# Row maximum as the bias of 32 small exponentials, for the second half of each attention strip

### Which function is being tuned?

```python
attn = jnp.einsum('bhct,bhcs->bhts', q, k) * DK ** (-0.5)
attn = attn + bias[None]
attn = attn.reshape(B, NW, NH, L, L) + _ATTN_MASK[None, :, None]
attn = jax.nn.softmax(attn, axis=-1).reshape(B * NW, NH, L, L)
out = jnp.einsum('bhts,bhcs->bhct', attn, v)
```

### What does the change do?

For half g = 1 of a strip VectorE no longer subtracts the row maxima from the 2048 columns. It negates the 32 maxima of each partition in place, and ScalarE computes the exponential of each of the 32 blocks of 64 columns with an instruction of its own, whose bias is that block's negated maximum. Half 0 is as before.

```diff
@@ scores(g), VectorE @@
                 own.step(e.tensor_reduce(row_max[:, g], prob[g][:, :, :, :], AX, ALU.max))
                 own.settle()
+                if g:
+                    e.tensor_scalar(row_max[:, g], row_max[:, g], -1.0, None, ALU.mult).then_inc(centered, 1)
+                    return
                 pr = prob[g][:, :, :, :].rearrange("p w h s -> p (w h) s")
                 e.tensor_tensor(pr, pr, row_max[:, g].rearrange("p w h -> p (w h)").unsqueeze(2)
                                 .broadcast_to([P, 32, L]), ALU.subtract).then_inc(centered, 1)
@@ exponentials(g), ScalarE @@
                 e.wait_ge(centered, t * 2 + g + 1 + OPEN)
+                if g:
+                    for w in range(8):
+                        for h in range(NH // 2):
+                            a = e.activation(prob[g][:, w, h, :], prob[g][:, w, h, :], ACT.Exp,
+                                             bias=row_max[:, g, w, h:h + 1])
+                    a.then_inc(exp_ready, 1)
+                    return
                 e.activation(prob[g][:, :, :, :], prob[g][:, :, :, :], ACT.Exp).then_inc(exp_ready, 1)
```

### What did one profiled run look like?

One profiled execution on the slowest core, in us unless ns is written; L12 is line 12 of the kernel. 1 busy time (PEld: TensorE's weight loads), 2 busy tenths in 40 slices (PEclk: granted clock), 3 DMA queues, 4 the chain that ended last, 5 costly groups with the idle time before them and its releaser, 6 DMA issues.

```text
span 7901.0 us, 55501 instructions
## 1 busy us (share of the span) xinstructions
PE 2606.9 (33%) x17554; PEld 1646.5 (21%) x17554; DVE 3353.6 (42%) x4140; ACT 2129.3 (27%) x3636; POOL 4730.4 (60%) x4944
## 2 busy tenths in 40 slices
PE   4668877776112122221212122221212121210012
PEld 3445544444111111111111111111111111110011
DVE  8997888887232242323322242322111111211267
ACT  2445555553111111111111111111111111110068
POOL 1111111112777777777777777777777777777674
PEclk8889998888556566565656566665656565655555
DMA  1001111001122222222222222221111111111168
GB/s 55 29 29 32 35 32 35 27 29 63 42 54 75 54 62 68 69 60 57 73 54 75 54 58 72 67 62 33 42 31 42 31 42 31 37 33 22 43 217 281
DMA packets 282175, 454.88 MB, mean 58 GB/s; under 512 B 120509, under 2 KB 201629, under 8 KB 259741
## 3 DMA queue, kind: packets, MB, share of 16 engines
q1 hardware_dynamic: 134358, 395.59, 13.7%
q0 software_dynamic: 147648, 56.99, 7.2%
HBM read 231.34 MB, written 220.90 MB: 57 GB/s over the span
## 4 chain that ended last, share of the span: by engine, by line
POOL 54%; issue 18%; DVE 2%; DMA 1%; ACT 1%; POOLq 0%; SPq 0%; PE 0%; ACTq 0%; DVEq 0%
POOL gath L1309 52%; ACT yo L1570 1%; DMA yo<-y_dram 1%; POOL got L1580 1%; DVE yo L1530 0%; DVE fin L1520 0%; POOL idx L1297 0%; SPq L1868 0%; POOL first L1719 0%; DVE sc L1460 0%; DVE s L1458 0%; DMA out<-fin 0%; DVE key_b L580 0%; POOLq L1297 0%; DVE sc L1470 0%
## 5 line engine op out<-in xcount | busy, mean ns | idle before, releaser
L1309 POOL DMA_INDIRECT gath<-node_rows,idx x4352 | 4157.5, 955 | 1316.9 <-issue 1316.1
L1265 PE MATMUL bank<-xm,w_s 128*128 128x512 f32 x1024 | 621.7, 756 | 3870.7 <-ACT scratch_i L1283 3857.3
L1221 DVE TENSOR_TENSOR adst_in<-bank,gath 128x256 f32<-128x256 f32 x68 | 53.4, 786 | 3004.8 <-DMA gath<-node_rows,idx 3004.8
L1286 ACT ACTIVATE bank<-diff 128x256 f32<-128x256 f32 x68 | 26.3, 387 | 4008.1 <-DVE diff L1238 4008.1
L1265 PEld LDWEIGHTS bank<-xm,w_s 128*128 128x128 f32 x1024 | 220.8, 240 | 4225.7 <-ACT scratch_i L1283 4112.9
L1051 POOL TENSOR_TENSOR scratch_i<-xc,dst_f 128x480 f32<-128x480 f32 x64 | 97.5, 1523 | 1201.3 <-ACT dst_f L968 1201.3
L1208 DVE TENSOR_TENSOR scratch_i<-bank,b_s 128x512 f32<-128x512 f32 x256 | 175.1, 690 | 954.1 <-PE bank L1273 556.4
L1273 PE MATMUL bank<-w_s,scratch_i 128*128 128x128 f32 x4096 | 520.7, 291 | 147.8 <-DVE scratch_i L1208 93.1
L1273 PEld LDWEIGHTS bank<-w_s,scratch_i 128*128 128x128 f32 x4096 | 505.0, 206 | 204.3 <-issue 107.4
L1283 ACT ACTIVATE scratch_i<-bank,b_s 128x512 f32<-128x512 f32 x512 | 344.9, 686 | 248.9 <-PE bank L1265 248.2
L1062 POOL TENSOR_TENSOR x<-xc,dst_f 128x512 f32<-128x512 f32 x64 | 134.2, 2117 | 375.4 <-ACT dst_f L968 375.4
(11 more groups left out here) (213 smaller groups left out, 5371.1 us busy)
## 6 DMA issues: line engine op xcount, KB each, us to landing
gath<-node_rows,idx POOLq DMA_INDIRECT x4352
y_dram<-scratch_i SPq DMA_DIRECT2D x64, 1024.0 KB, 3.9
yo<-y_dram SPq DMA_DIRECT2D x64, 1024.0 KB, 7.2
edge_rows<-rows SPq DMA_DIRECT2D x68, 768.0 KB, 3.3
line<-moved SPq DMA_DIRECT2D x21, 2048.0 KB, 7.0
moved<-line SPq DMA_DIRECT2D x20, 2048.0 KB
scratch_i<-in_x SPq DMA_DIRECT2D x64, 256.0 KB, 2.7
x_dram<-x SPq DMA_DIRECT2D x64, 256.0 KB, 2.1
```

The source lines that it names most:

```text
L1265: e.matmul(bank[:, k % 2, :], w1_s[:, k // 2, P * (k % 2):P * (k % 2) + P], xm[par][:, :], start=True, stop=True).then_inc(up_full, 1)
L1309: e.indirect_dma_start(gath[par][:, j, :], None, node_rows, bass.IndirectOffsetOnAxis(ap=idx[par][:, j:j + 1].bitcast(U32), axis=0)).then_ ...
```

### How long did it take before?

| | |
|---|---|
| time, median of 3 (lowest to highest) | 7899.23 us (7898.27 to 7905.93) |
| the profiled execution's time / its span | 7903.2 us / 7901.0 us |
| granted TensorE clock, mean over the span | 0.661 |
| VectorE busy, 200 to 400 us | 194.73 of 200 us |
| VectorE busy, 800 to 1200 us | 336.90 of 400 us |
| ScalarE busy, 200 to 400 us | 95.05 of 200 us |
| ScalarE busy, 800 to 1200 us | 233.22 of 400 us |
| L639, the subtraction, mean of one (128 x 2048) | 2292 ns |
| L975, the exponential, mean of one (128 x 2048) | 1914 ns |

### Did it help?

Run time went up by 0.94%.

| | before | after |
|---|---|---|
| time, median of 4 each | 7898.75 us | 7975.51 us (7968.32 to 7977.04) |
| ratio, with its 95% interval | | 1.0094 (1.0076 to 1.0111) |
| span of the profiled execution | 7901.0 us | 7972.9 us |
| VectorE / ScalarE busy, whole span | 3353.6 / 2129.3 us | 3290.0 / 2309.1 us |
| granted TensorE clock, 560 to 1900 us | 0.89 | 0.85 |

The kernel is 76.8 us slower. All of it arises in the attention stage: the first gather of GpSimd begins at 2018.9 us instead of 1946.7 us, 72.2 us later, and the spans of the two profiled executions differ by 71.9 us. The kernel before took 7903.2 us in its profiled execution, 4.5 us above its median; that is most of what lies between 71.9 and 76.8 us.

The account below looks back on a forecast made before the run. In attention, VectorE was taken as busiest, alternating with a nearly as long TensorE and ScalarE chain. 55 us lost in the cycles, less 15 us in the first strips and 5 us in the cycles, made +35 us: 7934 us, range 7885 to 7990.

Parts of the forecast that it names:

- the sum over the rounds: Attention stage: 55 us lost in eight cycles, less 15 us in the first strips and some 5 us in the cycles: +35 us.
- ScalarE's overrun: Behind half 1's exponential: new work overruns gaps by 2.7, 4.0 and 1.4 us; 6.9 us per three rounds, 55 us in all.
- a gain of 5 us on VectorE: In the eight cycles of three rounds, VectorE's saved time was to give back some 5 us.
- The cost of 32 small exponentials: ScalarE, half 1: 32 exponentials of 64 columns at an estimated 0.24 us, about 7.7 us, 5.8 us more than before.
- The first rounds: First seven or so strips: VectorE hardly idles, so 2.1 us are given back in each, 15 us.
- VectorE's 2.1 us helps little in the cycles: Cycle rounds: VectorE idles 13.24 us after its subtraction in the second type, and meets a later ScalarE in the others.
- The 0.4 us: Behind half 1's exponential: banks that TensorE fills meanwhile were to give some 0.4 us back each time.
- The rival that the prediction named: All 32 strips: VectorE sets the pace, ScalarE's slack swallows the rest; 67 us gained, 7832 us; chance of faster 0.14.

Follow-up runs that it names:

- the first filling: Changed kernel plus, from round 8 on, unused 128x512 float32 matmuls, 6 or 3 at the exponentials' wait and 4 ahead of the channel means: 7960.89 us, ratio 1.0071.

### Why the direction was right and the size was half of what was measured

The forecast was 7934 us, 35 us slower, in a range of 7885 to 7990 us; the kernel took 7975.51 us, 77 us slower. The step that failed is the sum over the rounds: it had no term for TensorE's clock, took ScalarE's overrun too small by 12 us, and counted a gain of 5 us on VectorE that did not come. Times "by the marks" are distances from one start of half 1's exponential to the next, from round 8 on, where rounds repeat in threes because the sorted keys are turned in one and turned back in the next.

**The main cause.** ScalarE takes the exponential of half 1 in 7.74 us instead of 1.92 us, and in its order this work stands in front of the copies on which TensorE's next attention, or the turn of the keys, depends. The 1.8 to 4.4 us that ScalarE had free there before are used up, and the rest delays the whole chain of rounds: 67 us by the marks, enlarged by 21 us where TensorE then runs more of its matmuls at its lower clock, and less 16 us gained before round 8. With this part alone, the subtraction kept on VectorE, the kernel took 7993.53 us, 86 us more than the kernel before beside it.

**The cost of 32 small exponentials: right.** The prediction took 0.30 us for a dense 128-column operation with a per-row operand, took off 64 columns and said 7.7 us for 32. Measured: 7.74 us. The Trainium skill (ScalarE: Activation LUTs, What ACT_TABLE_LOAD costs) gives 280 ns + 0.833 ns a column for such an instruction with a per-row bias, and an overlap of 93 ns with its neighbour. By these figures an estimate for 64 columns is 333 ns alone and 240 ns in a sequence; the trace agrees, with 341 and 242 ns.

**The first rounds: right.** VectorE hardly idles there, and the prediction gave back 2.1 us in each of the first seven strips, 15 us. The changed kernel was 15.7 us ahead at round 8.

**"VectorE's 2.1 us helps little in the cycles": right in this kernel, and not because VectorE's time is worthless.** The prediction still counted about 5 us for it in the rounds from 8 on; it was nothing. With ScalarE slowed, three rounds cost 10.8 us more than before with the subtraction and 11.2 us without. But with the subtraction removed and ScalarE left alone, the kernel was 57 us faster, 40 us of it in these same rounds. The overrun of ScalarE annuls that gain. At each turn of the keys TensorE waited up to 5.2 us for VectorE before the change; after it, up to 3.1 us for VectorE and then up to 5.4 us for ScalarE, so the 2.1 us are spent waiting for the other engine. The prediction's argument, 13 us idle behind the subtraction, told only of the one kind of round of three in which the saving has no value; for the others it named the later ScalarE, and that held.

**The overrun: the term that was sized a little too small.** Three gaps were read from one cycle (3.10, 1.75 and 4.38 us), so that ScalarE's 5.8 us of new work overran them by 2.7, 4.0 and 1.4 us, 8.1 us for three rounds. The prediction then gave 0.4 us back each time for banks that TensorE fills meanwhile, which left 6.9 us, 55 us in all. The gaps were read well: over 23 intervals the delay of ScalarE's next copy was 2.7, 4.4 and 1.4 us on average, 67 us in all. The 0.4 us did not appear. Two banks were indeed filled, and two copies ran at once in 1.07 us, but the next mark came later, not earlier, than the copies' delay alone would put it. Only with TensorE's waits filled in both kernels did the changed one regain 9 us behind the copies, 0.4 us an interval; whether this comes from the filled banks is not shown.

**The clock of TensorE: the term that was missing.** The sum ended at ScalarE's next copy; from there on every step was taken to last as long as before. It did not: another 21 us arose later in the rounds. After the transposes TensorE now waits up to 5.17 us for ScalarE, and runs on at the lower of its two levels, 1.2 instead of 2.4 GHz, for longer. These lines are from the timeline of TensorE in the changed kernel, and, below them, from the kernel before:

```profile
1137.56 1.18 PE L806 MATMUL bank<-pt,vb 128*64 128x64 f32 x16 [5.17 <-ACT pt L941]
1138.66 1.12 PE L784 MATMUL bank<-cst,prob 128*128 128x128 f32 x4
1139.71 1.18 PE L806 MATMUL bank<-pt,vb 128*64 128x64 f32 x16
1140.82 1.12 PE L784 MATMUL bank<-cst,prob 128*128 128x128 f32 x4
1141.86 1.03 PE L806 MATMUL bank<-pt,vb 128*64 128x64 f32 x16
...
1144.41 0.69 PE L806 MATMUL bank<-pt,vb 128*64 128x64 f32 x16
```

```profile
1114.91 1.18 PE L803 MATMUL bank<-pt,vb 128*64 128x64 f32 x16
1116.02 1.12 PE L781 MATMUL bank<-cst,prob 128*128 128x128 f32 x4
1117.07 1.09 PE L803 MATMUL bank<-pt,vb 128*64 128x64 f32 x16
1118.09 0.65 PE L781 MATMUL bank<-cst,prob 128*128 128x128 f32 x4
1118.68 0.73 PE L803 MATMUL bank<-pt,vb 128*64 128x64 f32 x16
```

The same sixteen matmuls take 1.18 us at the lower level and 0.73 us at the higher one; in this round the kernel before reached the higher one by the third group of sixteen, the changed kernel only with the fourth and last. A second place is the channel means, two matmuls that mostly come after a wait of 2.64 us in both kernels. In the changed kernel 14 of 23 took 3.1 to 3.8 us, in the kernel before 14 of 23 took 1.98 us; the means are 3.0 and 2.5 us, which makes 11 of the 21 us. The Trainium skill (TensorE: Matmul & The Clock Gate, HAM oscillation) describes a loop whose waits send the clock down again and again, so that each new batch of matmuls starts at half rate. The trace agrees in part: the granted clock is 0.85 from 560 to 1900 us against 0.89 before the change, but some of the means, 4 of 23 in the changed kernel, ran at the full rate after their wait.

That it is the clock and not the waits themselves was tested by filling the idle time with matmuls whose results nobody uses. The changed kernel fell from 1.0094 to 1.0037 times the kernel before, the kernel before with its own filling only to 0.9978. So of the 77 us between them about 30 us (77 less 47, with an uncertainty of some 20 us) vanish when both run at a mean clock of 0.91. By the marks 25 us vanish, and they do so behind ScalarE's copies: there the changed kernel lost 21 us without filling and regained 9 us with it, while the copies themselves came 5 us later.

By the marks the terms add up: 67 us of overrun and 21 us behind it, less the 16 us gained before, are 72 us, and the first gather began 72.2 us later. The prediction had 55, nothing, and 15 and 5 us.

**The rival that the prediction named**, VectorE setting the pace in all 32 strips and ScalarE's slack swallowing the rest (7832 us, 67 us faster), failed at the second half: the slack was too small in every interval from round 8 on. The size of the gain was nearly right, if not its reason, since VectorE idles in the later rounds: with the subtraction removed and ScalarE left alone, 57 of the 67 us were gained.

### What carries over to other kernels?

When work grows on an engine, read not its busy share (ScalarE stood at about 58% from 800 to 1200 us) but the idle time directly behind the grown instruction in the engine's order, for each kind of round, over all rounds. Moving work between two engines that feed the same point is not a sum of two separate measurements (here +86 and -57 us apart, +77 us together): where the longer branch decides, the saving on the other may vanish entirely. And where a new wait falls on TensorE, ask what the matmuls that follow would cost at the lower clock.

### What did the runs show of the hardware that was not expected?

- Useless matmuls made both kernels faster: 17 us (kernel before) and 45 us (changed kernel), with TensorE's granted clock from 560 to 1900 us at 0.91 instead of 0.89 and 0.85.
- A wait of 2.6 to 2.8 us ahead of the channel means is followed by either level of the clock, for the same two matmuls: 1.98 us or up to 3.78 us in the kernel before, 1.98 us or up to 3.67 us in the changed one.
- A 128x512 float32 matmul took 0.92 us at the full clock (3.70 us for four) and stands as two records in the profile; I had sized the first filling with 0.5 us, the time of one record.
